# Attention turns written out in one list, the first chunks routed among them, and a third norm whose root is taken by tokens

## What was changed

- Masked queries: ScalarE writes q twice, each with the heads of one parity scaled to zero, as it takes q out of the bank (two activations a chunk). GpSimd's masked copies of q and its copies of the tokens for v, one each a turn, are gone. The query rows are 98 and not 128 wide.
- Third norm: the variance is taken by tokens (four matmuls into one column each), ScalarE adds epsilon, GpSimd raises 98 x 4 numbers to the power of -1/2, four matmuls spread the root over the partitions, and one VectorE operation scales the centred tokens, which ScalarE has copied out of the bank. ScalarE's Ln, Exp and Square over 392 columns and two VectorE operations are gone.
- Order: no loops among the attention turns; one list, TURNS, says where every step goes. Chunks 0 to 2 are normed and routed 4 to 8 turns behind their attention, and the splits of the first expert weights into halves move from the start of attention to turns 3 to 7.
- First units: the first eight units are shared chunks 0 to 2, then pair 1 of chunks 0 and 1, then shared chunk 3, then pair 1 of chunks 2 and 3. Units 0 to 4 use one pair of banks for gate and up, so each waits for the product of the one before it.

```diff
+        qhead = qbuf[:, :, :, :].rearrange("p a b (i s) -> p (a b i s)", s=2 * SEQ).rearrange("p (i t s) -> p i t s", t=2, s=SEQ)
...
+        UNITS = ((0, 0), (0, 1), (0, 2), (1, 0), (1, 1), (0, 3), (1, 2), (1, 3))
+        LAST_OF_PAIR = (UNITS.index((0, 3)) + 1, UNITS.index((1, 3)) + 1)
...
+        TURNS = []
+        MID = {8: [("root", 0)], 12: [("root", 1)], 16: [("root", 2)],
+               7: [("residual", 0), ("centre", 0)], 11: [("shift", 0), ("residual", 1), ("centre", 1)], 15: [("shift", 1), ("residual", 2), ("centre", 2)],
+               9: [("norm", 0)], 13: [("share", 0), ("norm", 1)], 17: [("share", 1), ("norm", 2)],
+               10: [("highest", 0)], 14: [("admit", 0), ("highest", 1)], 18: [("admit", 1)]}
+        MID[12] += [("select", 0)]
+        MID[16] += [("select", 1)]
+        BEHIND = {3: [("split_high", 0)], 4: [("split_low", 0), ("split_high", 1)], 5: [("split_low", 1), ("split_high", 2)], 6: [("split_low", 2), ("split_high", 3), ("project", 0)],
+                  7: [("split_low", 3), ("variance", 0), ("eps", 0)], 8: [("centred", 0), ("spread", 0)], 9: [("logits", 0)],
+                  10: [("mark", 0), ("upper", 0), ("project", 1)],
+                  11: [("exp", 0), ("chosen", 0), ("variance", 1), ("eps", 1)], 12: [("lower", 0), ("scale", 0), ("centred", 1), ("spread", 1)],
+                  13: [("gates", 0), ("logits", 1)], 14: [("mark", 1), ("upper", 1), ("project", 2)],
+                  15: [("exp", 1), ("chosen", 1), ("variance", 2), ("eps", 2)],
+                  16: [("lower", 1), ("scale", 1), ("centred", 2), ("spread", 2), ("gate_up", 0)],
+                  17: [("gates", 1), ("logits", 2), ("highest", 2), ("upper", 2), ("lower", 2)], 18: [("project", 3)]}
+        TURNS += [("fetch", 2), ("normalise", 0)]
+        for n in range(2, PAIRS + 3):
+            TURNS += [("fetch", n + 1), ("begin", n)] + MID.get(n, []) + [("end", n), ("normalise", n - 1)] + BEHIND.get(n, [])
+        TURNS += [("shift", 2), ("mark", 2), ("exp", 2), ("chosen", 2), ("residual", 3), ("centre", 3), ("silu", 0), ("times", 0), ("select", 2), ("scale", 2),
+                  ("gated", 0), ("gate_up", 1), ("variance", 3), ("eps", 3), ("root", 3), ("share", 2), ("high", 0), ("centred", 3),
+                  ("low", 0), ("silu", 1), ("times", 1), ("gates", 2), ("sum", 0), ("sum", 1), ("spread", 3), ("norm", 3), ("admit", 2),
+                  ("gated", 1), ("high", 1), ("low", 1), ("gate_up", 2), ("logits", 3), ("highest", 3), ("shift", 3), ("upper", 3), ("exp", 3), ("mark", 3),
+                  ("chosen", 3), ("select", 3), ("lower", 3), ("silu", 2), ("times", 2), ("scale", 3), ("gated", 2), ("share", 3),
+                  ("gate_up", 3), ("down", 0), ("high", 2), ("low", 2), ("silu", 3), ("times", 3), ("gates", 3), ("gated", 3), ("admit", 3),
+                  ("gate_up", 4), ("down", 1), ("sum", 2), ("high", 3), ("low", 3), ("silu", 4), ("times", 4), ("gated", 4),
+                  ("gate_up", 5), ("down", 2), ("high", 4), ("low", 4), ("silu", 5), ("times", 5), ("gated", 5), ("split", 2),
+                  ("gate_up", 6), ("down", 3), ("high", 5), ("low", 5), ("silu", 6), ("times", 6), ("gated", 6),
+                  ("gate_up", 7), ("down", 4), ("sum", 3), ("high", 6), ("low", 6), ("silu", 7), ("times", 7), ("gated", 7)]
...
-            def project_v(j, s, n):
-                pe.wait_ge(xpair_ready, j + 1)
-                if n >= 1:
+            def project_v(j, s):
+                if j >= 1:
                     pe.wait_ge(vimg_ready, j)
-                pe.matmul(b_v[0:PW, 0:P], xpair[:, s, :], w(W_V, P), start=True, stop=True).then_inc(v_mm, 1)
-
-            def scores(j, s, n):
-                pe.wait_ge(qdiag_ready, j + 1)
+                pe.matmul(b_v[0:PW, 0:P], xn[:, j * PW:(j + 1) * PW], w(W_V, P), start=True, stop=True).then_inc(v_mm, 1)
...
-                pe.matmul(b_s[s][:, 0:CW], bandq[:, :], bandk[:, :], start=True, stop=False)
+                pe.matmul(b_s[s][0:PW, 0:CW], bandq[:, :, :].rearrange("p a b -> p (a b)"), bandk[:, :], start=True, stop=False)
                 for m in range(2):
-                    last = pe.matmul(b_s[s][:, 0:CW].rearrange("p (h m k) -> p h m k", h=HP, m=2)[:, :, m, :],
-                                     qdiag[:, s, m, :, :].rearrange("p a b -> p (a b)"), khead[:, s, m, :, :], start=False, stop=(m == 1))
+                    last = pe.matmul(b_s[s][0:PW, 0:CW].rearrange("p (h m k) -> p h m k", h=HP, m=2)[:, :, m, :],
+                                     qhead[:, 2 * j + m, :, :].rearrange("p a b -> p (a b)"), khead[:, s, m, :, :], start=False, stop=(m == 1))
...
-                    last = pe.transpose(b_pT[0:PW, hp * P:(hp + 1) * P], probs[:, s, hp, :, :].rearrange("p a b -> p (a b)"), ident)
+                    last = pe.transpose(b_pT[0:PW, hp * PW:(hp + 1) * PW], probs[:, s, hp, :, :].rearrange("p a b -> p (a b)"), c_(C_IDENT, PW, PW))
...
+                for t in range(TILES):
+                    last = pe.matmul(b_var[0:PW, t:t + 1], sq[:, c, t * PW:(t + 1) * PW], c_(C_MEAN, 1), start=True, stop=True)
+                last.then_inc(var_mm[2], 1)
+
+            def spread_out(c):
+                pe.wait_ge(rtok_ready, c + 1)
+                for t in range(TILES):
+                    last = pe.matmul(b_var[:, t * PW:(t + 1) * PW], rtok[:, c, t:t + 1].to_broadcast([PW, P]), c_(C_IDENT, PW, PW),
+                                     start=True, stop=True)
+                last.then_inc(spread_mm, 1)
...
+            def first_gate_up(k):
+                p, c = UNITS[k]
+                if k == 0:
                     pe.wait_ge(sshift_ready, PAIRS)
-                if c == 1:
+                if c == 0:
+                    pe.wait_ge(wgu_low, p + 1)
+                pe.wait_ge(x2l_ready, c + 1)
+                if k == 5:
                     pe.wait_ge(logits_ready, CH)
-                pe.wait_ge(x2l_ready, c + 1)
-                gate_up(c, 0, c, 0, first=(c < 2))
+                    pe.wait_ge(gT_ready, 3)
+                    pe.wait_ge(rank_ready, 3)
+                elif k:
+                    pe.wait_ge(prod_ready, k if k <= 4 else k - 1)
+                gate_up(p, c, p, int(k > 4 and k % 2))
...
-                act.activation(qT[:, c, :], bA[c][:, 0:CW], ACT.Identity, bias=qbias[:, :], scale=1.0 / HD ** 0.5).then_inc(q_ready, 1)
+                for t in range(2):
+                    last = act.activation(qhead[:, CI * c:CI * (c + 1), t, :], bA[c][:, 0:CW].rearrange("p (a b) -> p a b", a=CI), ACT.Identity, bias=qbias[:, t:t + 1], scale=qscale[:, t:t + 1])
+                last.then_inc(q_ready, 1)
...
+            def take_centred(c):
+
+                act.activation(x2[:, c, :], b_cen[:, 0:CW], ACT.Copy).then_inc(centred_ready, 1)
 
             def deviation_out(c):
                 act.wait_ge(var_mm[2], c + 1)
-                act.activation(logvar[:, 0, :], b_var[:, 0:CW], ACT.Ln, bias=c_(C_EPS, 1), scale=2.0).then_inc(logvar_ready[2], 1)
-                act.wait_ge(logvar_ready[2], c + 1)
-                act.activation(rstd[:, 0, :], logvar[:, 0, :], ACT.Exp, scale=-0.5).then_inc(rstd_ready[2], 1)
-                act.wait_ge(rstd_ready[2], c + 1)
-                act.activation(rstd2[:, 0, :], rstd[:, 0, :], ACT.Square).then_inc(rstd2_ready[2], 1)
+                act.activation(vareps[:, c, :], b_var[0:PW, 0:TILES], ACT.Identity, bias=c_(C_EPS, 1, PW), scale=2.0).then_inc(vareps_ready, 1)
...
             def norm_out(c):
-                dve.wait_ge(rstd2_ready[2], c + 1)
-                dve.scalar_tensor_tensor(rstd2[:, 0, :], b_var[:, 0:CW], EPS / 2, rstd2[:, 0, :], ALU.add, ALU.mult).then_inc(refine_step[2], 1)
-                dve.wait_ge(refine_step[2], 2 * c + 1)
-                dve.scalar_tensor_tensor(rstd[:, 0, :], rstd2[:, 0, :], -1.5, rstd[:, 0, :], ALU.add, ALU.mult).then_inc(refine_step[2], 1)
-                dve.wait_ge(refine_step[2], 2 * c + 2)
-                dve.tensor_tensor(x2flat[:, bass.ds(c * CW, CW)], b_cen[:, 0:CW], rstd[:, 0, :], ALU.mult).then_inc(norm_ready[2], 1)
-
-            start(stages, attend=lambda n: attend(n, n))
-            for n in range(2, FIRST):
-                attend(n, n)
-            with dve.Fori(0, LOOPS) as r:
-                for u in range(TILES):
-                    if u == 2:
-                        residual(r)
-                    attend(TILES * r + (FIRST + u), FIRST + u)
-                    if u == 3:
-                        norm_out(r)
-
-
-            def choose(c):
-
-                if c == 0:
-                    dve.wait_ge(pads_ready, 4)
+
+                dve.wait_ge(spread_mm, c + 1)
+                dve.wait_ge(centred_ready, c + 1)
+                dve.scalar_tensor_tensor(x2[:, c, :], x2[:, c, :], -1.0, b_var[:, 0:CW], ALU.mult, ALU.mult).then_inc(norm_ready[2], 1)
...
-            def fetch_tokens(j, s, n):
-
-                if n >= 2:
-                    pool.wait_ge(v_mm, j - 1)
```

(133 more changed lines are left out.)

398 lines of the change are left out of this document (169 added, 229 removed).

## What the kernel has to compute

```python
h = tok(x)                                              # patches, coordinates, first norm, projection
n = layernorm(h)                                        # second norm
q = (n @ Wq.T + bq + ocr_bias); k = n @ Wk.T + bk; v = n @ Wv.T + bv
scores = einsum('bqhd,bkhd->bhqk', q, k) / 4 + band     # band: 0.1 where |i - j| <= 5
h = h + softmax(scores) @ v @ Wo.T + bo
n = layernorm(h)                                        # third norm
logits = n @ router_w.T + bias
p, i = top_k(softmax(logits), 6); p = p / sum(p)        # each expert keeps its first 294 picks
h = h + shared(n) / 2 + sum over kept picks of p * (silu(n @ gate_e.T) * (n @ up_e.T)) @ down_e.T
```

## Baseline

| | before |
|---|---|
| median of three runs | 359.16 us (359.1 to 359.32) |
| the profiled execution, its own time | 358.9 us |
| its span in the trace | 357.1 us |
| TensorE busy (share of the span) | 325.7 us (91%) |
| VectorE / ScalarE / GpSimd busy | 236.8 / 207.7 / 265.3 us |
| matmuls and weight loads | 1862 each |
| mean granted clock of TensorE | 0.98 |
| TensorE busy from 200 to 340 us (the expert loop) | 140.00 of 140 us |
| TensorE busy from 40 to 70 us (into attention) | 25.97 of 30 us |

### Its profile

How to read it: one execution, slowest core, us unless ns; L and a number is a source line. 1 busy time by engine, 2 the same in 40 slices (tenths; PEclk the granted TensorE clock), 3 DMA queues, 4 the chain that set the end, 5 groups by cost and what they waited for, 6 DMA issues and landing times.

```text
span 357.1 us, 7184 instructions
## 1 busy us (share of the span) xinstructions
PE 325.7 (91%) x1862; PEld 274.3 (77%) x1862; DVE 236.8 (66%) x472; ACT 207.7 (58%) x488; POOL 265.3 (74%) x296
## 2 busy tenths in 40 slices
PE   3999878988888759899999999999999999999994
PEld 2543436766656548799999999999999999999992
DVE  0224788767756897666766766676676677667665
ACT  1117765775774455565666666566566656656662
POOL 2000358987663456799999999999999999999992
PEclk9999999999999759999999999999999999999999
DMA  8930000010000015895655655756645646546102
GB/s 301 383 98 2 0 0 2 2 45 0 2 2 0 1 40 148 217 223 135 170 149 140 179 128 145 182 120 156 175 119 169 166 122 178 148 133 179 45 0 90
DMA packets 15596, 40.12 MB, mean 112 GB/s; under 512 B 2136, under 2 KB 11360, under 8 KB 15584
## 3 DMA queue, kind: packets, MB, share of 16 engines
q1 hardware_dynamic: 15584, 39.98, 41.1%
HBM read 38.76 MB, written 1.20 MB: 112 GB/s over the span
## 4 chain that ended last, share of the span: by engine, by line
POOL 29%; PE 19%; issue 18%; DVE 13%; ACT 10%; DMA 3%; SPq 3%; POOLq 2%; ACTq 1%; DVEq 1%
POOL hid L1049 23%; DVE prod L908 5%; POOL wl L1007 4%; ACT act_g L726 4%; PE bank L345 3%; DMA pat<-patches 3%; SPq L315 2%; PE bank L410 2%; PE bank L441 2%; PE bank L419 2%; ACT wh L634 2%; PE bank L430 1%; PE bank L464 1%; PE bank L376 1%; DVE rstd L803 1%
## 5 line engine op out<-in xcount | busy, mean ns | idle before, releaser
L1049 POOL TENSOR_TENSOR hid<-prod,pat 128x392 f32<-128x392 f32 x128 | 145.8, 1159 | 14.5 <-DVE prod L908 12.9
L914 DVE TENSOR_TENSOR hidl<-hid,hidh 128x392 fp32r<-128x392 f32 x132 | 92.4, 700 | 64.0 <-ACT hidh L732 64.0
L732 ACT ACTIVATE hidh<-hid 128x392 fp32r<-128x392 f32 x132 | 69.5, 526 | 69.1 <-POOL hid L1049 68.9
L523 PE MATMUL bank<-x2h,wh 128*128 128x392 f32 x264 | 94.1, 357 | 0.7 <-ACT logits L710 0.5
L525 PE MATMUL bank<-x2h,wl 128*128 128x392 f32 x264 | 91.1, 345 | 0.0
L524 PE MATMUL bank<-x2l,wh 128*128 128x392 f32 x264 | 91.0, 345 | 0.0
L908 DVE TENSOR_TENSOR prod<-bank,act_g 128x392 f32<-128x392 f32 x132 | 73.4, 556 | 2.6 <-ACT act_g L726 2.4
L726 ACT ACTIVATE act_g<-bank 128x392 f32<-128x392 f32 x132 | 64.6, 489 | 15.2 <-PE bank L525 12.8
L523 PEld LDWEIGHTS bank<-x2h,wh 128*128 128x128 f32 x264 | 50.3, 191 | 5.3 <-issue 0.7
L524 PEld LDWEIGHTS bank<-x2l,wh 128*128 128x128 f32 x264 | 50.6, 192 | 0.0
L525 PEld LDWEIGHTS bank<-x2h,wl 128*128 128x128 f32 x264 | 50.4, 191 | 0.0
(11 more groups left out here) (125 smaller groups left out, 408.4 us busy)
## 6 DMA issues: line engine op xcount, KB each, us to landing
pat<-gate_scratch SPq DMA_DIRECT2D x60, 392.0 KB, 5.2
wraw<-experts SPq DMA_DIRECT2D x33, 192.0 KB, 2.4
pat<-patches SPq DMA_DIRECT2D x3, 1176.0 KB, 11.9
pat<-gate_scratch SPq DMA_DIRECT2D x16, 98.0 KB, 2.8
pat<-patches SPq DMA_DIRECT2D x2, 588.0 KB, 4.7
out<-xman SPq DMA_DIRECT2D x4, 196.0 KB, 2.1
wts<-weights SPq DMA_DIRECT2D x1, 691.0 KB, 6.5
cst<-consts SPq DMA_DIRECT2D x1, 520.5 KB, 6.7
```

What stands on the lines that cost most here:

```text
L523: pe.matmul(b[:, 0:CW], wh[:, hs, a:a + P], x2h[:, c, :], start=True, stop=False)
L732: act.activation(hidh[:, c, :], hid[:, c % 2, :], ACT.Copy).then_inc(hidh_ready, 1)
L914: dve.tensor_tensor(hidl[:, c, :], hid[:, c % 2, :], hidh[:, c, :].bitcast(F32), ALU.subtract).then_inc(hidl_ready, 1)
L1049: pool.tensor_tensor(hid[:, c % 2, :], prod[:, c % 2, :], gate, ALU.mult).then_inc(hid_ready, 1)
```

## Forecast, written ahead of the run

TensorE is full from about 150 us, so the start of that stretch counts. Winning 7 to 8 of 12.5 us behind attention, with attention ending about the same or a microsecond earlier, gave 8 us less: 351 us, range 345 to 357.

## Timing with the edit

Slower: a run takes 3.3% more time than it did.

The changed kernel takes 371.19 us (median of four runs, 369.93 to 373.04) against 359.13 us before (359.02 to 359.32): a ratio of 1.0332, 95% interval 1.0291 to 1.0373. It is 12.1 us slower. Its profiled execution took 371.56 us, with a span of 369.8 us where the kernel before had 357.1 us.

What follows compares the result with a forecast made beforehand.

Steps and rivals of the forecast that it cites:

- the half clock of the kernel before: TensorE, last twenty us from 110 to 140 us: granted clock 0.56 and 0.76 costs about 4.6 us, part of 12.5 at stake.
- The filling: Behind attention, to 140 us: shared units and pair 1 of two chunks fill TensorE's gap, winning 7 to 8 of 12.5 us.
- Chunk 3's chain: Behind attention: chunk 3's projection, norm, logits and exponentials still run one after another, an estimated 11 us.
- Silu 2 behind exponential 3: ScalarE's order behind attention: silu 2 waits for exponential 3, with a table load on the way; limits the gain, no own size.
- the one pair of banks: First expert units: units 0 to 4 share one pair of banks, a limit on the gain; no own size.
- That attention would end about where it did: Attention's end: TensorE's added 3 to 4 us offset by savings, so it ends about where it did or a microsecond earlier.
- The relief of GpSimd: Attention turns: GpSimd sheds 582 ns a turn of masked queries and the token copies; 2 to 3 us with weight splits.
- The shorter transposes: Attention turns, TensorE: each transpose loses 30 of 128 columns, about 0.13 of 0.57 us a turn, 2 us in all.
- The way to a slower time that the prediction named: Longer norm round through four in-order queues: 14 turns from turn 5 each wait 0.8 us longer, 11 us lost, ending at 362.

## Review

### Why the prediction was wrong

The prediction said 351 us, 8 us less than before; the kernel took 371.19 us, 12.1 us more.

**The main cause: TensorE's clock.** The changed kernel runs at half clock, on and off, from 96 to 147 us, for 37 us in all by the granted clock of its stretches, where the kernel before did for 13.6 us. With 64 extra matmuls in front of TensorE's waits, whose results nothing reads, the clock stayed full from 90 to 150 us and the kernel took 361.83 us: 9.4 us of the time are the clock. With the first 16 of them alone, among the turns, it took 367.58 us; so about 4 us are lost in the turns and 5 to 6 us behind them.

**The step that failed** is the one that counted the half clock of the kernel before (4.6 us) only as something to win back, and asked for the waits of the new order but not for what they do to the clock: a loss of clock stood at nothing in the sum. Filling gaps with routing did not keep the clock up. The routing put among the turns is small products (transposes of gates, a one-row bias, logits of 64 columns) which stand between one turn's scores and the next. At 96.1 us the clock fell, after a wait of 0.94 us for the gates of chunk 0 with such work behind it; in the kernel before, a wait of 0.79 us at the same moment was followed by scores and the clock held. It was no chance of one execution: in two more kernels with the same turns the clock fell at the same step, at about 96.4 us, after the same 0.94 us. Five matmuls of 392 columns put before those gates, behind a wait of 0.85 us, kept it. TensorE was busy for 3.06 of the 4 us in front of the fall, and for 3.10 of the same 4 us in the kernel before, so busy time did not warn of it. Whether the slightly longer pause or the small products behind it let the clock fall was not tested apart.

The Trainium skill's page "TensorE: Matmul & The Clock Gate", in its section on a second failure mode of the clock gate, tells of a kernel in which short pauses between groups of matmuls came so often that the clock went up and down between its two levels. This trace agrees in the swing: the clock was at half from 96.1 to 103 us, full, at half again from 109.8 to 113.2 us, full, and at half from 116.6 us. That the pauses alone make it is not shown here.

**The filling was to gain 7 to 8 us and gained next to nothing, even at full clock.** From the last projection of attention to the tenth product of the expert units, behind which the kernels run at one rate, it is 37.1 us in the kernel before, 43.7 us in the changed one, and 36.7 us in the changed one with the 64 extra matmuls (36.8 us in the kernel before with 32 of its own). So of the 20.2 us between forecast and measurement, an estimated 9 are the clock, 3 a later end of attention that remains at full clock, and some 7 this gain that did not come. Of its causes the next two points tell what is known.

**Chunk 3's chain was under-sized.** From the last projection to its exponentials the prediction took an estimated 11 us; it took 23.4 us, and 14.4 us in the kernel before. Part of it is the clock (projection 2.95 us instead of 1.59 us, centring 1.68 us instead of 0.93 us; with the clock held it is 17.3 us), part is the order: chunk 3's variance stands behind unit 1, which waited 3.09 us for unit 0's product. Yet the chain alone does not set the end. With all of chunk 3's steps put first, its masked gates were ready 10.1 us earlier and the kernel took 371.93 us, no better, because the units then started later.

**Silu 2 behind exponential 3, and the one pair of banks,** were named by the prediction as limits. The first was right as a mechanism: TensorE waited 5.12 us in front of unit 3, where silu 2 and two of the three table loads of 1.28 us stand before it (the kernel before has one load there), and product 2 comes 9.65 us behind product 1 even with the clock held. But moving silu 2 ahead took only 2.0 us off (369.23 us, with overlapping ranges), as the wait moved on to silu 3. Products 2 to 9 came 2.6 us apart, and 2.5 us with the clock held, against 1.65 us in the expert loop. Whether the one pair of banks is to blame stays open: a run with two pairs for units 3 and 4 lost the clock at another wait, and took 366.09 us against 361.83 us.

**That attention would end about where it did** was wrong by 5.7 us (the last projection at 117.30 us instead of 111.57 us). With the clock held it starts at 114.56 us: 2.7 us are the clock, and 3.0 us are the routing in the turns and its waits, of which the extra matmuls in front of chunk 0's gates may themselves make up to 0.9 us. Up to turn 13 the two kernels go in step (its scores at 92.14 and 91.85 us). Turn 14 is 2.6 us behind, for the gates of chunk 0 and the logits of chunk 1 stand in front of it and part of them runs at half clock; and in front of the projection there is a new wait of 1.81 us for the running count over chunk 1's gates, which reads the same bank. The relief of GpSimd, 582 ns a turn, was to give 2 to 3 us together with the splits of weights that move into the turns; net of the norm and routing put there, nothing of it is seen: from the scores of turn 0 to those of turn 13 it is 37.9 us, and 37.7 us before. The shorter transposes came as forecast (0.12 us less a turn, 0.13 us forecast) and bought no shorter turn either.

**The way to a slower time that the prediction named,** each turn waiting 0.8 us longer, was not what happened: the turns did not stretch evenly; the loss came with the clock, from the first routed chunk on.

About 3 us are left at nearly full clock in both kernels (361.83 us against 358.94 us for the kernel before with extra matmuls of its own, half of whose half-clock time remained). In their two profiled executions 2 us of difference stand at the start of the last projection (114.56 and 112.51 us) and still 2 us at the tenth product (151.28 and 149.27 us). By these two executions, what is left is lost before attention ends; which of the steps among the turns costs it was not tested.

### What to carry to other kernels

Where steps of small matmuls are moved into another stage, ask what the clock will do there, not only who waits: look at the granted clock by stretch, and at the pauses and small products between two groups of large matmuls. A cheap way to split clock from waiting is to put extra matmuls of real data, with results that nothing reads, in front of the waits: here that parted the 12.1 us into 9.4 us of clock and 2.7 us of the rest in one run. Set against the same trick on the kernel before, the rest is about 3 us. An order that shortens the longest chain gains nothing if it pays with the work that was to fill the gap; compare where the steady stretch starts.

### What the runs showed of the hardware

- The granted clock fell from 1.00 to 0.50 at 96.1 us, with TensorE busy for 3.06 of the last 4 us and no pause above 0.94 us; with five extra matmuls of 392 columns (1.15 us) there it was 1.00 for the next 10 us.
- More work on TensorE made the kernel faster: 64 matmuls more, 9.4 us less.
- Put in the wrong place they cost: 16 extra matmuls took 5.57 us at half clock, in front of a unit that was ready.
- GpSimd's power of 98 x 4 numbers takes 1.04 us, as long as its subtraction over 128 x 392 (1.02 us).
- Eight matmuls into one column each take 0.85 us, nearly as long as the product of 392 columns which they replace (0.88 us): their weight loads are busy for 0.77 us of it.
